# Longer attention rings, running sums of the experts on GpSimd, and a later second chain in a two-layer decoder

**Trace summary.** One profiled execution on the slowest core, in us unless ns is written; L12 is line 12 of the kernel. 1 busy time (PEld: TensorE's weight loads), 2 busy tenths in 40 slices (PEclk: granted clock), 3 DMA queues, 4 the chain that ended last, 5 costly groups with the idle time before them and its releaser, 6 DMA issues.

```text
span 1401.9 us, 22866 instructions
## 1 busy us (share of the span) xinstructions
PE 1235.1 (88%) x6959; PEld 788.6 (56%) x6959; DVE 973.4 (69%) x2613; ACT 818.6 (58%) x1627; POOL 707.5 (50%) x1069
## 2 busy tenths in 40 slices
PE   8899999997777788999889999999977777789997
PEld 3444566764434466777634445667634344667775
DVE  6676554567776657888875765445777866678887
ACT  2554344557876655666535543445579766566664
POOL 3323342356777646565622243313578776565554
PEclk9999999999998889999998999999999988899999
DMA  5000200000000011111100002000000000211111
GB/s 189 1 1 1 78 1 1 1 16 1 2 16 1 2 46 46 46 46 46 48 16 1 1 1 78 1 1 1 16 1 1 16 2 1 60 31 47 52 47 38
DMA packets 18875, 35.00 MB, mean 25 GB/s; under 512 B 1806, under 2 KB 6466, under 8 KB 18626
## 3 DMA queue, kind: packets, MB, share of 16 engines
q1 hardware_dynamic: 18754, 33.54, 7.6%
HBM read 32.48 MB, written 1.05 MB: 24 GB/s over the span
## 4 chain that ended last, share of the span: by engine, by line
PE 60%; POOL 13%; DVE 11%; issue 11%; ACT 5%; POOLq 0%; DVEq 0%; ACTq 0%
POOL shared_acf L1715 7%; PE low_banks L817 4%; PE low_banks L963 4%; PE low_banks L965 3%; PE low_banks L964 3%; PE bank L789 3%; PE bank L776 2%; PE low_banks L905 2%; PE low_banks L903 2%; PE low_banks L904 2%; PE bank L839 2%; PE low_banks L804 2%; PE low_banks L839 2%; PE bank L635 2%; PE bank L849 2%
## 5 line engine op out<-in xcount | busy, mean ns | idle before, releaser
L1715 POOL TENSOR_SCALAR shared_acf<-shared_acf,drin 128x512 bf16<-128x512 f32 x256 | 177.9, 695 | 57.4 <-DVE drin L1540 38.4
L1176 ACT ACTIVATE shared_acf<-shared_bd 128x512 f32<-128x512 int8 x256 | 160.1, 627 | 49.6 <-POOL shared_acf L1715 44.2
L930 PE MATMUL low_banks<-cb,shared_acf 128*128 128x128 bf16 x1024 | 105.9, 230 | 69.7 <-DVE shared_bd L1532 37.6
L930 PEld LDWEIGHTS low_banks<-cb,shared_acf 128*128 128x128 bf16 x1024 | 73.1, 102 | 138.7 <-POOL shared_acf L1715 85.2
L1754 POOL TENSOR_SCALAR hidden_r<-hid_extra 128x512 fp32r<-128x512 f32 x128 | 108.4, 848 | 72.2 <-ACT hid_extra L1190 52.7
L1754 POOL TENSOR_SCALAR hidden_r<-shared_bd 128x512 fp32r<-128x512 f32 x128 | 96.9, 758 | 90.3 <-ACT shared_bd L1190 82.6
L1566 DVE TENSOR_TENSOR hidden_r<-hid_extra,hidden_r 128x512 fp32r<-128x512 f32 x128 | 100.2, 797 | 43.0 <-POOL hidden_r L1754 42.9
L1459 DVE CUSTOM_DVE_ANT_0 low_banks<-low_banks,cb 128x128 f32<-128x128 f32 (+3 forms) x256 | 118.7, 518 | 15.7 <-PE low_banks L736 15.4
L963 PE MATMUL low_banks<-hidden_r,weights_r 128*128 128x512 f32 x256 | 106.6, 416 | 24.8 <-DVE shared_acf L1579 13.4
L1532 DVE COPY shared_bd<-low_banks 128x512 bf16<-128x512 bf16 x256 | 105.3, 414 | 27.6 <-PE low_banks L930 26.1
L1566 DVE TENSOR_TENSOR hidden_r<-shared_bd,hidden_r 128x512 fp32r<-128x512 f32 x128 | 91.0, 711 | 22.5 <-POOL hidden_r L1754 22.5
(11 more groups left out here) (292 smaller groups left out, 3470.1 us busy)
## 6 DMA issues: line engine op xcount, KB each, us to landing
w1F<-in_f_w SPq DMA_DIRECT2D x40, 256.0 KB, 2.7
w2F<-in_f_w SPq DMA_DIRECT2D x40, 256.0 KB, 2.7
masked_v<-in_c_g SPq DMA_DIRECT2D x2, 704.0 KB, 4.1
masked_v<-in_c_u SPq DMA_DIRECT2D x2, 704.0 KB, 5.4
X<-in_x SPq DMA_DIRECT2D x4, 256.0 KB, 3.5
wBk<-in_b_wk SPq DMA_DIRECT2D x1, 1024.0 KB, 10.0
out<-shared_acf SPq DMA_DIRECT2D x4, 256.0 KB, 3.4
cb<-in_const_b SPq DMA_DIRECT2D x1, 864.0 KB, 14.2
```

The lines of the kernel that those rows point to most:

```text
L930: last = tr(bf_bank(2 + j % 2)[:, k * P:k * P + P], Pb[:, j % 4, k * P:k * P + P], ident_b)
L1176: av(Ed[:, j % 4, :], y8[:, j % 4, :], ACT.Exp, scale=1.0 / GRID, accum_out=dsum[:, j % 4:j % 4 + 1]).then_inc(rs["d_exp"], 1)
L1715: g.tensor_scalar(Pb[:, j % 4, :], Ed[:, j % 4, :], drin[:, j % 4:j % 4 + 1], 8.0, ALU.mult, ALU.add).then_inc(rs["d_p4"], 1)
```

**Timings so far.**

| | before |
|---|---|
| median of 3 runs | 1403.96 us (1400.03 to 1404.54) |
| profiled execution | 1403.64 us, span 1401.9 us |
| PE busy | 1235.1 us (88%) |
| DVE busy | 973.4 us (69%) |
| ACT busy | 818.6 us (58%) |
| POOL busy | 707.5 us (50%) |
| chain that ended last | PE 60%, POOL 13%, DVE 11%, issue 11%, ACT 5% |
| groups of F whose sum runs on GpSimd (L1760) | 12 in both rounds |
| groups of F whose sum runs on VectorE (L1589) | 48 in both rounds |

**Computes.**

```python
# C: top 2 of 8 experts, 176 wide
gating = jnp.sum(jax.nn.one_hot(topk_idx, E) * softmax(topk_scores)[..., None], axis=-2)
hidden = silu(einsum('bsd,edm->ebsm', x, w_g)) * einsum('bsd,edm->ebsm', x, w_u)
y = einsum('bse,ebsd->bsd', gating, einsum('ebsm,emd->ebsd', hidden, w_d))

# D: 16 heads of 8 channels; quantize() rounds to multiples of 1/16
attn = einsum('bhnd,bhmd->bhnm', quantize(q), quantize(k))
attn = quantize(softmax(quantize(attn * sm_scale), axis=-1))
z = einsum('bhnm,bhmd->bhnd', attn, quantize(v))

# F: top 4 of 16 experts, 512 wide
hidden = gelu(einsum('bld,efd->blef', x, w1) + b1)
exp_out = einsum('blef,edf->bled', hidden, w2) + b2
fused = jnp.sum(w[..., None] * take_along_axis(exp_out, topi[..., None], axis=2), axis=2)
return x + fused
```

**Change tried.**

`POOL_SUMS` rises from 8 to 30, so that all sums of F but the last two of a round are made on GpSimd. The second sample's chain in F is put two steps later in E and four to six steps later in the gates, and GpSimd's normalisations for it move by two steps. In D the rings `Ed`, `Pb`, `dsum` and `drin` have 6 places instead of 4; `y8` keeps 4. In C the gates of the second slot are turned in step 10 instead of 8, and TensorE waits for the turned gates only ahead of the matmul that reads them.

```diff
+ED_RING = 6
-for ... (8, 1, "gateT"), (14, 0, "Y")):
+for ... (10, 1, "gateT"), (14, 0, "Y")):
     _place("C", _i, "C", *_p)
...
-for _i, _p in ((5, "T"), (6, "scores"), (8, "exp"), (9, "probs"), (11, "turn"), (12, "out")):
+for _i, _p in ((7, "T"), (8, "scores"), (10, "exp"), (11, "probs"), (13, "turn"), (14, "out")):
     _place("F", _i, "E", 1, _p)
-for _i, _p in ((18, "T"), (18, "x2"), (19, "gate"), (20, "rank"), (22, "gate2"), (25, "gateT")):
+for _i, _p in ((22, "T"), (22, "x2"), (23, "gate"), (24, "rank"), (28, "gate2"), (31, "gateT")):
     _place("F", _i, "F", 1, _p)
...
-LOADS, POOL_SUMS = E1 + LONE - 2, 8
+LOADS, POOL_SUMS = E1 + LONE - 2, SLOTS * E1 - 2
...
# TensorE, stage C
                             if m == 0:
                                 pe.wait_ge(rs["f_xl"], s + 1)
-                                pe.wait_ge(rs["piece_free"], NTH["C", s, "gateT"] + 1)
...
+                            if m == 0:
+                                pe.wait_ge(rs["piece_free"], NTH["C", s, "gateT"] + 1)
                             mm(bank[4 + i % 2][:], spread0[:, m * P:m * P + P], GT[:, s, :], start=True,
...
# ScalarE, stage D
-                            if j >= 4:
-                                act.wait_ge(rs["d_p4"], j - 3)
-                            av(Ed[:, j % 4, :], y8[:, j % 4, :], ACT.Exp, scale=1.0 / GRID,
+                            if j >= ED_RING:
+                                act.wait_ge(rs["d_p4"], j - ED_RING + 1)
+                            av(Ed[:, j % ED_RING, :], y8[:, j % 4, :], ACT.Exp, scale=1.0 / GRID,
...
# VectorE, stage D
-                            if j >= 4:
-                                dve.wait_ge(rs["d_p4"], j - 3)
+                            if j >= ED_RING:
+                                dve.wait_ge(rs["d_p4"], j - ED_RING + 1)
...
# GpSimd, stage D
-                        if j >= 4:
-                            pool.wait_ge(rs["d_pT"], j - 3)
+                        if j >= ED_RING:
+                            pool.wait_ge(rs["d_pT"], j - ED_RING + 1)
...
# GpSimd, stage F
-                        for part in {1: (0,), 2: (1, 2), 3: (3, 4)}.get(i, ()):
+                        for part in {3: (0,), 4: (1, 2), 5: (3, 4)}.get(i, ()):
                             norm("E", 1, part)
-                        for part in {15: (0,), 16: (1, 2), 17: (3, 4)}.get(i, ()):
+                        for part in {17: (0,), 18: (1, 2), 19: (3, 4)}.get(i, ()):
                             norm("F", 1, part)
```

More of the change, by code:

```diff
@@ L108 @@
 _place("B", 17, "C", 0, "gateT")
-for _i, *_p in ((2, 1, "T"), (3, 1, "gate"), (4, 1, "rank"), (6, 1, "gate2"), (8, 1, "gateT"), (14, 0, "Y")):
+for _i, *_p in ((2, 1, "T"), (3, 1, "gate"), (4, 1, "rank"), (6, 1, "gate2"), (10, 1, "gateT"), (14, 0, "Y")):
     _place("C", _i, "C", *_p)
@@ L341, in decoder @@
         x2 = sb("x2", [P, T])
-        dsum = sb("dsum", [P, 4])
-        drin = sb("drin", [P, 4])
+        dsum = sb("dsum", [P, ED_RING])
+        drin = sb("drin", [P, ED_RING])
         kpT = sb("kpT", [P, SLOTS, P])
@@ L462, in decoder @@
         at = carver(shared_acf)
-        Ed = at([P, 4, S], F32)
-        Pb = at([P, 4, S], BF16)
+        Ed = at([P, ED_RING, S], F32)
+        at([P, FA - ED_RING * S], F32)
+        Pb = at([P, ED_RING, S], BF16)
         at = carver(shared_bd)
@@ L929, in _ @@
                             for k in range(T):
-                                last = tr(bf_bank(2 + j % 2)[:, k * P:k * P + P], Pb[:, j % 4, k * P:k * P + P], ident_b)
+                                last = tr(bf_bank(2 + j % 2)[:, k * P:k * P + P], Pb[:, j % ED_RING, k * P:k * P + P], ident_b)
                             last.then_inc(rs["d_pT"], 1)
@@ L1173, in _ @@
                             act.wait_ge(*rounded(rs, j))
-                            if j >= 4:
-                                act.wait_ge(rs["d_p4"], j - 3)
-                            av(Ed[:, j % 4, :], y8[:, j % 4, :], ACT.Exp, scale=1.0 / GRID,
-                               accum_out=dsum[:, j % 4:j % 4 + 1]).then_inc(rs["d_exp"], 1)
+                            if j >= ED_RING:
+                                act.wait_ge(rs["d_p4"], j - ED_RING + 1)
+                            av(Ed[:, j % ED_RING, :], y8[:, j % 4, :], ACT.Exp, scale=1.0 / GRID,
+                               accum_out=dsum[:, j % ED_RING:j % ED_RING + 1]).then_inc(rs["d_exp"], 1)
                         if i in EARLY_SPLITS["D"]:
@@ L1537, in _ @@
                             dve.wait_ge(rs["d_exp"], j + 1)
-                            if j >= 4:
-                                dve.wait_ge(rs["d_p4"], j - 3)
-                            v.reciprocal(drin[:, j % 4:j % 4 + 1], dsum[:, j % 4:j % 4 + 1]).then_inc(rs["d_rin"], 1)
+                            if j >= ED_RING:
+                                dve.wait_ge(rs["d_p4"], j - ED_RING + 1)
+                            v.reciprocal(drin[:, j % ED_RING:j % ED_RING + 1], dsum[:, j % ED_RING:j % ED_RING + 1]).then_inc(rs["d_rin"], 1)
                         if i < 2 * UNITS and i not in ACT_ROUNDS:
@@ L1712, in grid_probs @@
                         pool.wait_ge(rs["d_rin"], j + 1)
-                        if j >= 4:
-                            pool.wait_ge(rs["d_pT"], j - 3)
-                        g.tensor_scalar(Pb[:, j % 4, :], Ed[:, j % 4, :], drin[:, j % 4:j % 4 + 1], 8.0,
+                        if j >= ED_RING:
+                            pool.wait_ge(rs["d_pT"], j - ED_RING + 1)
+                        g.tensor_scalar(Pb[:, j % ED_RING, :], Ed[:, j % ED_RING, :], drin[:, j % ED_RING:j % ED_RING + 1], 8.0,
                                         ALU.mult, ALU.add).then_inc(rs["d_p4"], 1)
```

**Outcome.** New time over old: 1.004, so close to no change.

The changed kernel took 1407.66 us (median of 9 runs, 1405.9 to 1410.38) beside 1402.67 us for the kernel before in the same comparison (9 runs): 1.004 times the time before, interval 1.0025 to 1.0055. By this ratio it is slower by 0.4%, about 5.6 us. The profiled span is 1408.7 us.

The account below looks back on a forecast made before the run. It took D as spread with no engine full, early F as a chain of stalls, and steady F as TensorE busy 40 of 40 us. Sum: 1404 - 11 - 9 - 1 + 8 = 1391 us, range 1377 to 1407.

Parts of the forecast that it names:

- the charge for the moved sums: Steady F: 22 more GpSimd sums a round, 1290 ns each, fit its idle time; charged 8 us in all.
- the lag of three steps: F: GpSimd's part for the next step comes about 1.3 us later once in four steps, mostly hidden by this lag.
- The strongest way to the other side: F: GpSimd falls behind at 44 moved sums, TensorE waits 0.7 us each, 31 us, giving 1414 us; slower had chance 0.17.
- The rings of six places: D: ScalarE runs two units further ahead of GpSimd; a quarter of its 44 us wait goes, 11 us off.
- The later second chain: Early F: the 2.7 us wait goes and perhaps a third of 5.1 us, over two rounds about 9 us off.
- The gates of C: C: the later wait for the turned gates may give 1 us more.

**Why the prediction was wrong.**

The prediction was 1391 us, faster; the kernel took 1407.66 us, slower by 0.4%. The main cause of the slower time is the move of 22 sums a round from VectorE to GpSimd: with only these put back the changed kernel took 1376.6 us, 31 us less.

- **The step that failed: the charge for the moved sums.** It was 8 us for the 44 sums of both rounds, on the ground that GpSimd had the room (24.68 us busy of 40) and that the lag of three steps between a step's high part and its outer matmuls mostly hides a high part that comes late. The cost was 31 us, 0.71 us for each sum: in the steady part a group took 6.45 us where it had taken 5.75. GpSimd did have the room: a fill of 1.6 us in the place of each sum, with no wait, left the groups at 5.74 us apart. What busy time does not show cost the rest, in two parts. The kernels of the first three rows leave the moved sums out, and GpSimd makes a fill, or an addition of the same shape, on idle memory in their place:

| on GpSimd, in place of the sum | group to group | share of the time before |
|---|---|---|
| fill, no wait for the weighted output | 5.74 us | 0.9845 (0.9815 to 0.9874) |
| addition, no wait | 6.04 us | 0.9915 (0.9888 to 0.9942) |
| fill, with the wait | 6.15 us | 0.9983 (0.9971 to 0.9996) |
| the sum itself, with the wait (the change) | 6.45 us | 1.004 (1.0025 to 1.0055) |

- **The larger part is the wait in order, 0.40 us a group.** GpSimd's program puts the sum of a group ahead of the next high part, and the weighting that it sums comes late, behind VectorE's low part. GpSimd stood 53.0 us before its sums (15.1 us with the sums back on VectorE), while the next high part waited behind. TensorE in turn stood 36.0 us for low parts and weightings ahead of its outer matmuls, 19.6 us with the sums back. VectorE's own wait for high parts also grew, to 93.5 us from 61.8, but that alone is no sign of a cost: it was 91.4 us with the fill and no wait, where nothing was lost. Work that only had to be done some time was put where the next step had to pass. With the sum placed one step later GpSimd's wait shrank to 7.5 us and the kernel took 1398.3 us; at the same time the sums held VectorE back more (its busy time rose from 985.3 to 1009.4 us). A share of these 0.40 us is not waiting but the exclusion of the next point: with the waits, low parts meet high parts oftener (one half of them takes 997 ns with the fill and the waits, 864 ns with the fill alone). How large that share is was not measured.
- **The other part is that the two engines exclude each other, 0.30 us a group.** While GpSimd adds two operands from SBUF and VectorE subtracts with two operands in SBUF, the one that starts second stands. In the kernel with additions and no wait, a subtraction started 0.12 us behind an addition took 1.71 us and not 0.69, and ended 0.54 us after the addition. In the changed kernel the sum mostly starts behind a subtraction, and it is the sum that is held: 1659 ns at the median, 1256 at the least; where VectorE's split of a weight follows, that takes 1.77 us and not 0.68. Beside a fill, an instruction that writes zeros and reads nothing, a subtraction took 0.68 us. With the waits kept, VectorE's busy time was 985.3 us with the sums and 968.0 us with the fill; without them it was 1005.6 us with the additions and 952.3 us with the fill. The Trainium skill, "SBUF — State Buffer", section "Who interferes with whom", says that a VectorE instruction with two inputs in SBUF contends with a GpSimd instruction that reads SBUF and not with one that only writes, and that the port pair which they share is an exclusive lock. This case's traces agree, by 1.71 us beside an addition and 0.68 us beside a fill. The prediction charged the addition to GpSimd alone, at 1290 ns, the time of a subtraction in C; the sums that the kernel before already made on GpSimd took 1474 ns at the median, the moved ones 1595 ns on the mean, and VectorE's time as well.
- The two parts add up to 0.70 us, and the fourth row has 0.71. By the times, with 1402 us for the kernel before, the addition adds 0.7% or 10 us where there is no wait and 0.6% or 8 us where there is one, the wait 1.4% or 19 us with the fill and 1.25% or 18 us with the addition. That leaves 0.26% or 4 us between the fill without a wait and the sums put back, within the intervals. The intervals of the two runs without a wait are about 4 us to either side, so the split of the cost by times is rough, while the group distances repeat in both rounds to 0.04 us.
- **The strongest way to the other side, as the prediction had it, was right in the larger part of its mechanism**: that GpSimd waits for the weighted output, then adds, and TensorE loses 0.7 us at each moved sum, 31 us. That its 0.7 us meets the total is partly luck, since 0.30 us of it comes from the exclusion, which it did not have. The sum of the prediction set it aside with the lag of three steps. As the timelines read, the late high part is not hidden: VectorE needs it for the low part, the next weighting stands behind that low part, and the next sum waits for that weighting. So the two engines form a loop of their own, which the lag of TensorE does not cut. The chain that ended last fits this for the changed kernel, where the sum, the high part, the low part and the outer matmul lie on it, but with the fill and the wait it runs through VectorE's low part and weighting and no instruction of GpSimd (585 to 640 us). How the wait becomes TensorE's time is thus argued from the timelines, and no run shows it by itself.
- **The rings of six places were right, and their size nearly so.** Forecast were 11 us; D became 9.4 us shorter over both rounds. ScalarE's wait for a place fell by 30 us, from 44.2 to 14.5 us, so that a third of the wait removed became time, where a quarter of the whole wait had been counted.
- **The later second chain met its size, but not by its terms.** Forecast were 9 us; F reached its seventh group 10.0 us sooner over both rounds, 4.2 and 5.8 us. TensorE's wait of 2.7 us for the normalised x is gone and that for weighted outputs fell from 5.1 to 1.8 us in the first round, more than counted; but a new wait of 2.9 us a round appeared, for the probabilities of E. In the second round the granted clock in this stretch was also higher, 0.98 and not 0.89 (0.91 in both in the first). How much each gave is open.
- **The gates of C were mis-sized.** Forecast was 1 us; C became 6.1 us shorter. Before, TensorE stood 3.0 us a round at step 8 of C for the second slot's gates; after, that wait is gone. The granted clock in C rose with it, from 0.96 and 0.97 to 1.00 and 0.99 in the two rounds, which the forecast did not count.
- Together the parts other than the sums were forecast to gain 21 us, and with the sums put back the kernel gained 25 us. No run takes them apart from each other; their shares are read from the cut of the two traces.

**What to carry to other kernels.**

Before work moves to an engine with idle time, look at where in that engine's program it stands: if its input comes late, what follows in the program waits too, and if that feeds the engine which makes the input, the two fall into step and no busy share shows it. A wait that grows is not a cost by itself: ask whether the engine that waits had time to spare. Count elementwise work that reads SBUF on GpSimd against VectorE's time too where VectorE reads two operands from SBUF. And when a change has several parts, time the one with the doubtful sign apart: here the other parts gained 25 us together and the moved sums lost 31.

**What the hardware showed that was not expected.**

GpSimd's addition of 128x512 floats took 1032 ns at the least (1038 at the median) when both inputs were the same stretch of memory, and 1262 ns at the least with two stretches, so a stand-in for an instruction has to read what the instruction reads. VectorE's busy time in a profile holds time in which it was shut out by GpSimd: the same split of weights shows as 0.68 us beside a fill and as 1.77 us beside a sum.
